# First two heads of each attention layer copied inside SBUF, second half of the projections moved among the leading steps

### Which function is being tuned?

```python
qkv = jnp.einsum('bnc,cd->bnd', x.reshape(B, N, C), qkv_w) + qkv_b
q, k, v = qkv.reshape(B, N, 3, nh, hd).transpose(2, 0, 3, 1, 4)
q, k = _apply_rope_cat(q, rope), _apply_rope_cat(k, rope)          # layer A only
attn = softmax(einsum('bhqd,bhkd->bhqk', q * SCALE, k))            # C: + rel_h + rel_w; D: 7 x 7 window
out = einsum('bhqk,bhkd->bhqd', attn, v)
x = x + out @ proj_w + proj_b
```

### Which lines change?

Heads 0 and 1 (`DIRECT`) no longer wait for a store and a gather: SyncE copies their rows from `hi`/`lo` (in C also from `part`) straight into `qs`, `ks` and `qb`, and issues the stores of the first two projections, and the gathers of heads 2 and 3, behind these copies. `hi` and `lo` become halves of one tile `hl`, so that a store takes two DMAs instead of three; the DRAM copies are laid out head by head, with the rows of a head next to each other. The projections of heads 6 to 11 move from steps -20 to -17 (A: -18 and -17) to steps -1 and 4 (A), 2 and 6 (C), 1 and 4 (D); in A the rotation and its sum follow them by 2 and 3 steps. Their splits also wait until the direct copies have been read. The relative position tables are loaded by one DMA each instead of six.

```diff
--- before.py
+++ after.py
@@ -69,11 +69,12 @@
 VTILES = 4
 
 
+DIRECT = 2
+DIRECT_IN = {"A": 16 * 4, "C": 16 * 7, "D": 16 * 4}
 HEAD_IN = {"A": 16 * 2, "C": 16 * 3, "D": 16 * 2}
 MAX_IN = 16 * MR
-STORE_OUT = 16 * 3
+STORE_OUT = 16 * 2
 PARTS_OUT = 16 * 3
-COPIES = (((0, 0), (0, 2), (1, 1)), ((0, 0), (0, 1), (1, 2)))
 OUT_IN = 16 * 2 * NHF
 
 
@@ -318,8 +319,9 @@
         m.rdn = [sb(attn, f"rdn{i}", [NT * HC, P]) for i in range(NC)]
         m.mx = [sb(attn, f"mx{i}", [P, NT]) for i in range(2)]
         m.nm = [sb(attn, f"nm{i}", [NT, MR, P], F32R) for i in range(2)]
-        m.hi = [sb(attn, f"hi{i}", [CP, N], F32R) for i in range(2)]
-        m.lo = [sb(attn, f"lo{i}", [CP, N], F32R) for i in range(2)]
+        m.hl = [sb(attn, f"hl{i}", [CP, 2, N], F32R) for i in range(2)]
+        m.hi = [hl[:, 0, :] for hl in m.hl]
+        m.lo = [hl[:, 1, :] for hl in m.hl]
         m.raw = [sb(attn, f"raw{i}", [CP, N]) for i in range(2)]
 
         with ExitStack() as first:
@@ -354,8 +356,8 @@
         m.hc = [sb(scan, f"hc{i}", [P, N]) for i in range(HCS)]
 
 
-    m.qkd = nc.dram_tensor("qk_split", (2, 3, C, N), F32, kind="Internal").ap()
-    m.qbd = nc.dram_tensor("q_parts", (6, C, N), BF16, kind="Internal").ap()
+    m.qkd = nc.dram_tensor("qk_split", (2, NH, PARTS, N), F32, kind="Internal").ap()
+    m.qbd = nc.dram_tensor("q_parts", (NH, BR, N), BF16, kind="Internal").ap()
     m.dtd = nc.dram_tensor("dt_rows", (2, CP, N), F32, kind="Internal").ap()
 
     def sem(name):
@@ -465,7 +467,7 @@
 
 
 NORM = {"A": -34, "C": -34, "D": -34}
-JOB_AT = {"A": (-24, -23, -18, -17), "C": (-24, -23, -20, -19), "D": (-24, -23, -20, -19)}
+JOB_AT = {"A": (-24, -23, -1, 4), "C": (-24, -23, 2, 6), "D": (-24, -23, 1, 4)}
 TOKENS_AT = {"A": (-20, -19), "C": (-22, -21), "D": (-22, -21)}
 JOB_LAGS = {"A": dict(job=0, raw=0, rot=2, turn=2, sum=3, hi=4, lo=4, store=4),
             "C": dict(job=0, hi=0, lo=0, store=0),
@@ -531,9 +533,11 @@
     return keys, queries
 
 
-def heads_before(L):
-
-    return sum(HEAD_IN[K] for K in ATTN[:ATTN.index(L)]) * NH // NBUF
+def heads_due(L, h):
+
+    earlier = [(K, g) for K in ATTN[:ATTN.index(L)] for g in range(h % NBUF, NH, NBUF)]
+    earlier += [(L, g) for g in range(h % NBUF, h + 1, NBUF)]
+    return sum(DIRECT_IN[K] if g < DIRECT else HEAD_IN[K] for K, g in earlier)
 
 
 def stored_before(L):
@@ -728,7 +732,7 @@
 
     def arrived(h):
 
-        pe.wait_ge(m.h.heads[h % NBUF], heads_before(L) + HEAD_IN[L] * (h // NBUF + 1))
+        pe.wait_ge(m.h.heads[h % NBUF], heads_due(L, h))
 
     def relative(h, axis):
 
@@ -888,6 +892,8 @@
 
         if i >= 2:
             act.wait_ge(m.h.stored[i % 2], stored_before(L) + STORE_OUT)
+            for h in range(DIRECT):
+                act.wait_ge(m.h.heads[h], heads_due(L, h))
         if L == "A":
             act.wait_ge(s.rotated, i + 1)
             nc.scalar.activation(m.hi[i % 2][:], m.raw[i % 2][:], ACT.Copy).then_inc(s.hi, 1)
@@ -1015,6 +1021,8 @@
             dve.wait_ge(s.part_hi, c + 1)
         if i >= 2:
             dve.wait_ge(m.h.stored[i % 2], stored_before(L) + STORE_OUT)
+            for h in range(DIRECT):
+                dve.wait_ge(m.h.heads[h], heads_due(L, h))
         hi, lo = m.hi[i % 2][:].bitcast(F32), m.lo[i % 2][:]
         if L == "A":
             nc.vector.tensor_tensor(lo, m.raw[i % 2][:], hi, ALU.subtract).then_inc(s.lo, 1)
@@ -1168,35 +1176,63 @@
     def store(i):
 
         which, c = JOBS[i]
-        rows = slice(c * CP, (c + 1) * CP)
-        for p, r in COPIES[which]:
-            sp.wait_ge((s.hi, s.lo)[p], i + 1)
-            part = (m.hi, m.lo)[p][i % 2][:].bitcast(F32)
-            sp.dma_start(m.qkd[which, r, rows, :], part).then_inc(m.h.stored[i % 2], 16)
+        heads = m.qkd[which, c * HC:(c + 1) * HC]
+        sp.wait_ge(s.hi, i + 1)
+        sp.wait_ge(s.lo, i + 1)
+        two, one = pair_of(which, i, slice(0, CP))
+        sp.dma_start(heads[:, 0:2 * HD, :].rearrange("h (d r) n -> h d r n", r=2), two) \
+            .then_inc(m.h.stored[i % 2], 16)
+        sp.dma_start(heads[:, 2 * HD:PARTS, :], one).then_inc(m.h.stored[i % 2], 16)
+
+    def pair_of(which, i, rows):
+
+        hl = m.hl[i % 2].bitcast(F32)
+        if which == 0:
+            return hl[rows, :, :], hl[rows, 0, :]
+        return hl[rows, 0:1, :].broadcast_to([rows.stop - rows.start, 2, N]), hl[rows, 1, :]
+
+    def direct(i):
+
+        which, _ = JOBS[i]
+        sp.wait_ge(s.hi, i + 1)
+        sp.wait_ge(s.lo, i + 1)
+        for h in range(DIRECT):
+            dst = (m.qs, m.ks)[which][h].bitcast(F32)
+            two, one = pair_of(which, i, slice(h * HD, (h + 1) * HD))
+            sp.dma_start(dst[ROW_Q:ROW_Q + 2 * HD, :], two).then_inc(m.h.heads[h], 16)
+            sp.dma_start(dst[ROW_Q + 2 * HD:ROW_M, :], one).then_inc(m.h.heads[h], 16)
+
+    def direct_parts():
+
+        sp.wait_ge(s.part_lo, 1)
+        for h in range(DIRECT):
+            r = 0
+            for n in THREE:
+                sp.dma_start(m.qb[h][r * HD:(r + n) * HD, :],
+                             m.part[0][h * HD:(h + 1) * HD, 0:n, :]).then_inc(m.h.heads[h], 16)
+                r += n
 
     def part_store(c):
 
-        rows = slice(c * CP, (c + 1) * CP)
         sp.wait_ge(s.part_lo, c + 1)
         r = 0
         for n in THREE:
-            sp.dma_start(m.qbd[r:r + n, rows, :].rearrange("p r n -> r p n"),
-                         m.part[c][:, 0:n, :]).then_inc(s.parts_out, 16)
+            dst = m.qbd[c * HC:(c + 1) * HC, r * HD:(r + n) * HD, :].rearrange("h (d r) n -> h d r n", r=n)
+            sp.dma_start(dst, m.part[c][:, 0:n, :]).then_inc(s.parts_out, 16)
             r += n
 
     def load(h):
 
 
-        u, row = h % NBUF, h * HD
-        rows = slice(row, row + HD)
+        u = h % NBUF
         for i in range(2):
             sp.wait_ge(m.h.stored[i], stored_before(L) + STORE_OUT * (h // HC + 1))
         if L == "C":
             sp.wait_ge(s.parts_out, PARTS_OUT * (h // HC + 1))
-            sp.dma_start(m.qb[u][:], m.qbd[:, rows, :]).then_inc(m.h.heads[u], 16)
+            sp.dma_start(m.qb[u][:], m.qbd[h]).then_inc(m.h.heads[u], 16)
         q, k = m.qs[u].bitcast(F32), m.ks[u].bitcast(F32)
-        sp.dma_start(q[ROW_Q:ROW_M, :], m.qkd[0, :, rows, :]).then_inc(m.h.heads[u], 16)
-        sp.dma_start(k[ROW_Q:ROW_M, :], m.qkd[1, :, rows, :]).then_inc(m.h.heads[u], 16)
+        sp.dma_start(q[ROW_Q:ROW_M, :], m.qkd[0, h]).then_inc(m.h.heads[u], 16)
+        sp.dma_start(k[ROW_Q:ROW_M, :], m.qkd[1, h]).then_inc(m.h.heads[u], 16)
 
     def collect(h):
 
@@ -1214,11 +1250,17 @@
     for n in steps_in(plan):
         for kind, i in plan.get(n, []):
             if kind == "store":
-                store(i)
-            if kind == "part_store":
+                direct(i) if i < 2 else store(i)
+            if kind == "part_store" and i > 0:
                 part_store(i)
             if (kind, i) == (("part_store", 0) if L == "C" else ("store", 1)):
-                for h in range(NBUF):
+                if L == "C":
+                    direct_parts()
+                store(0)
+                store(1)
+                if L == "C":
+                    part_store(0)
+                for h in range(DIRECT, NBUF):
                     load(h)
         if n >= LATER_AT and n % 2 == 0 and (n - LATER_AT) // 2 < len(later):
             dst, src, arrived = later[(n - LATER_AT) // 2]
@@ -1699,7 +1741,7 @@
     loads = [(m.hot_in[:], d["onehot"]), (m.far_in[:], d["far"]), (m.spread_in[:], d["spread"]),
              (m.lorows[:], d["lorows"])]
     for i in range(2):
-        loads += [(m.rel_in[i][r * HD:(r + 1) * HD], d[("rel_h", "rel_w")[i]]) for r in range(BR // HD)]
+        loads += [(m.rel_in[i][:], d[("rel_h", "rel_w")[i]])]
     for L in ("C", "D"):
         w = m.w[L]
         loads += [(w.qkv[:], d[f"qkv_w{L}"]), (w.proj[:], d[f"proj_w{L}"])]
@@ -1708,7 +1750,7 @@
     return loads
 
 
-FIRST_IN, SCAN_IN, LATE_IN = 16 * 8, 16 * 15, 16 * (4 + 2 * (BR // HD) + 7)
+FIRST_IN, SCAN_IN, LATE_IN = 16 * 8, 16 * 15, 16 * (4 + 2 + 7)
 
 
 def build(nc, d, out):
@@ -1809,7 +1851,8 @@
     at = np.arange(H)[:, None] - np.arange(H)[None, :] + H - 1
     for n in ("h", "w"):
         table = i[f"L2_conv_rel_pos_{n}"]
-        d[f"rel_{n}"] = table[np.minimum(at, table.shape[0] - 1)].transpose(2, 0, 1)
+        spans_of = table[np.minimum(at, table.shape[0] - 1)].transpose(2, 0, 1)
+        d[f"rel_{n}"] = np.concatenate([np.repeat(spans_of, r, axis=0) for r in THREE])
     d["in_w"] = chunks(i["L1_conv_in_proj_w"].T)
     d["out_w"] = i["L1_conv_out_proj_w"].T
     d["conv_w"] = i["L1_conv_conv_w"].reshape(CP, 9)
```

### Where does the old version spend its time?

The page is one execution under the profiler, slowest core; times in us unless marked ns, Lnnn a source line. Parts: engine busy times, 40 slices in busy tenths (PEclk is TensorE's granted clock), DMA queues, the critical chain, the costliest instruction groups (busy, mean ns, idle before and its releaser), DMA issues.

```text
span 1027.1 us, 10442 instructions; the slowest of 8 cores (1013.1 to 1027.1 us)
## 1 busy us (share of the span) xinstructions
PE 845.1 (82%) x3882; PEld 408.1 (40%) x3882; DVE 622.7 (61%) x599; ACT 430.4 (42%) x718; POOL 181.4 (18%) x93
## 2 busy tenths in 40 slices
PE   5789999986966767684788599999999979688886
PEld 2344444433322222222214356566565534333432
DVE  3676777751666898899856376666666404343432
ACT  1316666663144342342212225655656531144450
POOL 2300009200004567484521000000000000000000
PEclk9959999999895678796699759999999998788897
DMA  3351222100005545455542440111010012411101
GB/s 97 111 184 30 70 66 54 33 7 6 1 18 124 134 110 126 123 126 125 128 72 63 142 165 25 30 40 37 30 31 23 7 23 78 169 57 55 42 25 37
DMA packets 26898, 72.49 MB, mean 71 GB/s; under 512 B 6096, under 2 KB 7720, under 8 KB 26848
## 3 DMA queue, kind: packets, MB, share of 16 engines
q1 hardware_dynamic: 25248, 69.96, 25.1%
q10 hardware_dynamic: 1600, 1.87, 0.6%
HBM read 48.00 MB, written 18.87 MB: 65 GB/s over the span
## 4 chain that ended last, share of the span: by engine, by line
PE 31%; DMA 10%; DVE 5%; ACT 3%; SPq 2%; issue 1%; ACTq 1%; DVEq 0%
PE ring L791 7%; DMA ks<-qk_split 6%; PE px L821 6%; PE ring L766 5%; PE ring L796 4%; PE ring L743 3%; DMA dts<-dt_rows 3%; PE ring L710 2%; PE px L1318 1%; ACT pt L950 1%; PE ring L703 1%; DVE mx L1067 1%; PE ring L655 1%; ACTq L941 1%; DVE hs L1579 1%
## 5 line engine op out<-in xcount | busy, mean ns | idle before, releaser
L1067 DVE TENSOR_REDUCE mx<-ring 128x1 f32<-128x1024 f32 (+1 forms) x240 | 265.4, 1138 | 144.9 <-PE ring L766 144.5
L950 ACT ACTIVATE pt<-ring 128x512 f32<-128x512 f32 (+1 forms) x480 | 249.6, 571 | 153.0 <-PE ring L791 90.7
L791 PE MATMUL ring<-qs,ks 114*128 114x512 f32 (+1 forms) x480 | 193.2, 444 | 18.9 <-ACT pt L950 11.9
L766 PE MATMUL ring<-ks,qs 112*128 112x512 f32 (+1 forms) x480 | 154.7, 438 | 31.0 <-issue 14.9
L1631 POOL TENSOR_TENSOR hc<-hs,crep 128x1024 f32<-128x1024 f32 x47 | 114.5, 2439 | 211.8 <-DVE hs L1579 206.2
L791 PEld LDWEIGHTS ring<-qs,ks 114*128 114x128 f32 x480 | 89.0, 195 | 149.0 <-ACT pt L950 119.3
L821 PE MATMUL px<-pt,vo 128*32 128x512 f32 (+2 forms) x1008 | 146.9, 575 | 0.0
L1304 PE MATMUL ring<-duh,spread 96*128 96x512 f32 x192 | 80.6, 557 | 74.0 <-DVE hs L1579 68.0
L1579 DVE TENSOR_TENSOR_SCAN hs<-dts,ring 128x1024 f32<-128x1024 f32 x48 | 109.7, 2286 | 33.4 <-ACT dts L1460 31.4
L766 PEld LDWEIGHTS ring<-ks,qs 112*128 112x128 f32 x480 | 95.0, 214 | 86.4 <-issue 45.7
L1304 PEld LDWEIGHTS ring<-duh,spread 96*128 96x128 f32 x192 | 44.5, 252 | 134.1 <-DVE hs L1579 103.4
(11 more groups left out here) (166 smaller groups left out, 676.6 us busy)
## 6 DMA issues: line engine op xcount, KB each, us to landing
dts<-dt_rows SPq DMA_DIRECT2D x48, 512.0 KB
qk_split<-hi SPq DMA_DIRECT2D x24, 384.0 KB, 4.5
qs<-qk_split SPq DMA_DIRECT2D x36, 192.0 KB
ks<-qk_split SPq DMA_DIRECT2D x36, 192.0 KB
qk_split<-lo SPq DMA_DIRECT2D x12, 384.0 KB, 9.5
oc<-os SPq DMA_DIRECT2D x72, 32.0 KB
qb<-q_parts SPq DMA_DIRECT2D x12, 192.0 KB
dt_rows<-xn ACTq DMA_DIRECT2D x4, 384.0 KB, 4.6
```

The source lines that it names most:

```text
L766: last = nc.tensor.matmul(out[:, f * HF:f * HF + nk], qs[0:ROW_M, t * P:(t + 1) * P], ks[0:ROW_M, k0:k0 + nk], start=True, stop=True)
L791: last = nc.tensor.matmul(m.wps[:, f, 0:nq], ks[0:ROWS, t * P:(t + 1) * P], qs[0:ROWS, q0:q0 + nq], start=True, stop=L != "C")
L950: nc.scalar.activation(m.pt[g % PTB][:, f * nq:(f + 1) * nq], m.wps[:, f, 0:nq], ACT.Exp, scale=1.0 if L == "C" else HD ** -0.5).then_inc( ...
L1067: nc.vector.tensor_reduce(out, ps, AX.X, ALU.max).then_inc(s.mx_used, 1)
```

### How fast was the old version?

| | |
|---|---|
| time, median of 3 runs | 1029.92 us (1026.88 to 1030.98) |
| profiled execution | 1028.93 us; span of its slowest core 1027.1 us |
| busy over the span | PE 82%, DVE 61%, ACT 42%, POOL 18% |
| layer A, first scores of a head to second pass | first scores at 51.20 us, first `weights` matmul at 70.62 us |
| layer C, the same | 588.14 us and 611.63 us |
| layer D, the same | 887.15 us and 901.20 us |
| row maxima of one step (L1067, DVE) | 1.138 us mean |
| conversions of one q projection in C | ACT `hi` 1.11 and `part` 1.10 us, DVE `lo` 1.28, `raw` 1.27 and the last third 1.22 us |

### Faster or slower?

Change in run time: +1.5%.

The changed kernel took 1046.32 us, median of 4 runs (1040.1 to 1049.33), against 1030.45 us before: a ratio of 1.0152, 95% interval 1.0109 to 1.0195. It is slower by 1.5%, where 1021 us were forecast. The ratios leave out executions in a slower state, the medians in us count them: one of the kernel before (1049.23 us) and, further down, one of the changed kernel with channel-major copies (1031.69 us, without which its median is 1018.45).

A forecast was written before the change was run, and what follows sets the result against it. It took each attention layer, where the change acts, as bound by q and k's DRAM round trip: 31 us removed less 23 added leaves 8, plus 1 for the clock, giving 1021 us, 1010 to 1033 in 8 of 10 cases.

The forecast's parts named there:

- 31 us of earlier scores: Leading steps: skipping the DRAM round trip lets TensorE start about 10 us earlier in A, 12 in C, 9 in D.
- 23 us for the projections moved among the leading steps: Leading steps: two moved projections, less overlapping reductions, add 8 us in A (one, with two rotations), 10 in C, 5 in D.
- 1 us for the clock: Leading steps, mostly C and D: a shorter gap may keep the clock at full speed, counted as 1 us gained.
- strongest case for slower: Leading steps: clock falls to half, five moved projections at about 7.3 us add some 18 us, about 1038; slower overall: 0.19.
- estimate of 4 to 6 us for a direct copy: Ahead of first scores: direct copies need one DMA flight after the split, 4 to 6 us with their issues.
- Steady steps stay as they are: Steps behind the leading ones: forecast unchanged, as was the scan, with no gain or loss counted.

### Why was the prediction wrong?

**Main cause.** The kernel got 1.5% slower (1046.3 against 1030.5 us) because the new DRAM layout makes every store of a projection walk 6 heads outermost. In the traces such a store keeps 0.37 of the DMA engines busy at 122 GB/s; the old one, with 96 rows outermost, 0.87 at 263 GB/s. The layout alone, with neither direct copies nor moved projections, took 1057.0 us, a ratio of 1.0241; the same kernel with nothing changed but the layout in DRAM, rows by channel instead of by head, took 1007.7 us, a ratio of 0.9807. With the q and k copies of before put back into the changed kernel it took 1035.4 us, and with the full change and copies laid out by channel, whose stores have 96 rows outermost and whose gathers 48, 1020.9 us.

**How slow stores reach the path.** The splits of the second pair of projections write the tiles that the stores read. In the changed kernel ScalarE waited for them for 16.4 us in A, 11.3 in C and 13.1 in D, with VectorE and TensorE in order behind it, so the second passes started 8.6, 5.2 and 10.8 us later than before (medians of the cores). Of that, 3.0, 2.0 and 2.5 us came behind the maxima, in the DMA that takes them to `qs`; the stores of the second pair are issued at that time, but no run separates the two.

**The step that failed first.** The prediction was a sum: 31 us of earlier scores, since heads 0 and 1 skip the round trip through DRAM, less 23 us for the projections moved among the leading steps, and 1 us for the clock. The stores, and the gathers of all other heads, stood in it at nothing, without a reason; it had no term for their rate. Measured, the first pair's stores took 23.8 us from first issue to first gather in D, against 10.0 before (medians of the cores). Its range (1010 to 1033) and its strongest case for slower (1038 us, all through the clock) had no place for the time measured. The diff showed the change of shape: an access with 6 outermost in place of one with 96. The kernel before showed the price of such a shape already: its gathers, 3 outermost, ran at a DMA share of 0.20 and 76 GB/s.

**What it had right: the start.** It gave 31 us of earlier starts (about 10, 12 and 9 in A, C and D). In the changed kernel first scores came 8.2, 12.0 and 10.2 us earlier, 30.4 in all; with the q and k copies of before put back into it, 8.7, 12.0 and 10.2, 30.9 in all. The estimate of 4 to 6 us for a direct copy of q or k with its issues fits: these landed 3.2 to 3.3 us after their issue (median), at about 0.6 us for each issue.

**The second step that failed: what is added between first scores and second pass.** It put the moved projections at 23 us (8, 10 and 5). With the old q and k copies, the time from first scores to second pass grew by 10.5, 16.5 and 10.8 us, 37.8 in all; with copies by channel by 10.1, 14.4 and 9.6, 34.1 in all; in the changed kernel by 16.8, 17.2 and 21.0, 55 in all. So this term was too small by 11 to 15 us even with quick stores. Part is the wait for the buffers, 5.9 us in D even with stores at the old rate; part is the projection itself, 6.29 us in D against 3.65 at full clock, with its split behind it and hardly any maxima made meanwhile. So the 31 us gained at the start were spent again ahead of the second pass: with the old q and k copies the direct copies and moved projections together came out 0.5% slower than before (1.0015 to 1.0086), and with the quick channel-major copies the kernel was not faster with both (0.9882, 0.9812 to 0.9951) than with neither (0.9807, 0.9773 to 0.9841).

**The clock.** That it might still fall in the leading steps was named as the strongest other way: five moved projections at 7.3 us each, 18 us more, about 1038 us in all (the prediction's own terms give 1040: 1029.9 - 31 + 23 + 18.3). It did fall, to 0.61 in the row below, but only for some of them: in the changed kernel the five took 3.67 us in A, 4.80 and 6.00 in C, and 3.60 and 5.66 in D, which is 5.5 us more than five at 3.65. That adds to the loss but does not make it: with stores at the old rate the clock fell as well (a projection of 6.29 us in D), and the kernel took 1035.4 us. This row is the window of the changed kernel in D that holds the one of 5.66 us (clock, DMA share and GB/s are the last three figures):

```profile
903.00:913.00 10.00, 6.97 (x14) 3.03 (x14) 3.41 (x4) 1.02 (x1) 0.00 (x0) 0.61 0.25 92
```

**"Steady steps stay as they are".** They did not, for the same reason in reverse: the gathers of a head became quick. D's part behind the start of the second pass went from 126.2 to 117.9 us, because a gather of 48 adjacent rows lands in 3.5 us (median; 4.0 for `ks`), where in the kernel before the gathers on D's chain of waits took 7.4 to 8.2 behind the first heads. With the old gathers back it was 128.6 us, with channel-major ones 113.4.

```profile
936.49 7.85 DMA ks<-qk_split
```

```profile
qs<-qk_split SPq DMA_DIRECT2D x30, 192.0 KB, 3.5
```

The first line is from the kernel before (the chain of waits: start, us), the second from the changed one (DMA issues: count, size, median us to landing).

**Left open.** Why the direct copies, by themselves and with quick stores, cost 0.9% (1016.1 against 1007.7 us) is not shown by an experiment. The traces give a reading. With direct copies the stores are issued only behind eight copies, which in D take 6 us of SyncE from first copy to first store; the splits of the second pair then wait 7.0, 10.1 and 6.7 us in A, C and D for these stores, where in the trace without direct copies no split waits for a store, and D's lead is 5.0 us longer. Splits with tiles of their own, which would take this wait away, were not tried.

### What carries over to other kernels?

When a diff reshapes a DMA, read the outermost dimension of both sides before anything else: bytes, rows and the number of DMAs can stay the same while the rate falls to less than half. Choose a DRAM layout in which store and gather both begin with a multiple of 16, as the 96 and 48 rows here, which kept 0.87 and 0.75 of the DMA engines busy, where 6 and 3 kept 0.37 and 0.20. And follow a head start to the event that the next stage waits for: here, with the old q and k copies, scores that came 31 us earlier moved no second pass forward, since the work that had filled the gap came back in front of it; filling the gap costs nothing only while it exists.

### What did the runs show of the hardware?

The rate of a DMA went with its outermost dimension in each case seen: 3 parts 76 GB/s at a share of 0.20, 6 heads 122 GB/s at 0.37, 48 rows 170 GB/s at 0.75, 96 rows 263 GB/s at 0.87 (all in D). The same 192 KB gather was also quicker to issue, at a median of 0.42 us instead of 0.72 for `ks`, once its rows were adjacent. And one observation of the clock: with DRAM copies by channel and nothing else of the change that moves work, TensorE stood idle for 1.12 us ahead of D's scores, and their first pairs ran in 0.56 us at a granted clock of 1.00 (later ones at 0.50); in the kernel before, idle for 5.09 us, it was 0.50 over all leading steps of D, and a pair took 0.87 us.
